# Rows scaled on GpSimd at the scatter, transposed by the expert jobs as they land, with an early table of seventeen jobs

## The diff under test

Gamma and beta are applied on GpSimd (`shape_rows`), one tile at a time, and the token's weight is multiplied in as the payload is filled. `weigh_rows` is gone: a job transposes the gathered rows themselves, and `send` takes the destination from them. The buffers for gathered rows grow from 6 to 12, and loads of rows and of weights are separate calls. The early table covers 12 tiles and 17 jobs; its count adds the pair that is not yet in the running total, and the first gather waits for the scatters of twelve tiles. The lists at the seam are laid anew on all engines, with filler matmuls in other places. The core of the diff, with the lists of TensorE and GpSimd:

```diff
-EARLY = 13
-EARLY_TILES = 10
-EARLY_LANES = 16
+EARLY = 17
+EARLY_TILES = 12
+EARLY_LANES = 32
...
             def turn_g(j):
...
-                after(pe, rows_ready, j)
-                pe.transpose(gT_ps, xw_sb[j % 3][:, :], ident).then_inc(g_turned, 1)
+                pe.wait_ge(l_job[j % ROW_RING], 16 * (j // ROW_RING + 1))
+                pe.transpose(gT_ps, g_sb[j % ROW_RING][:, 0:D], ident).then_inc(g_turned, 1)
...
             def count_early():
-                after(pe, total_ready, EARLY_TILES - 1)
+                after(pe, total_ready, EARLY_TILES - 3)
...
+                after(pe, both_ready, EARLY_TILES - 1)
                 mm(early_count_ps, ones_b, total_b[:, 0], stop=False)
-                mm(early_count_ps, ones_b, total_b[:, 1], start=False)
+                mm(early_count_ps, ones_b, total_b[:, 1], start=False, stop=False)
+                mm(early_count_ps, ones_b, both_b[:, 0], start=False, stop=False)
+                mm(early_count_ps, ones_b, both_b[:, 1], start=False)
...
             rank(12)
+            keep_warm(1, idle_bank)
             turn_a(15)
             route(14)
             cross_project(15)
+            keep_warm(6, ko_bank)
+            keep_warm(2, idle_bank)
+            keep_warm(3, idle_bank)
+            turn_xn(15)
+            keep_warm(4, idle_bank)
             turn_g(0)
+            route(15)
+            turn_g(1)
             gate_up(0)
-            turn_xn(15)
-            turn_g(1)
-            route(15)
+            turn_g(2)
+            turn_g(3)
             gate_up(1)
-            turn_g(2)
             down(0)
...
-            def weigh_rows(j):
-
-                k, m = j % RING, j % (2 * RING)
...
-                nc.vector.scalar_tensor_tensor(
-                    out=xp_sb[j % 2][:, :], in0=g_sb[k][:, 0:D], scalar=g_sb[k][:, D:D + 1],
-                    in1=norm_w[:, 0], op0=ALU.mult, op1=ALU.mult).then_inc(xp_ready, 1)
...
-                nc.vector.tensor_copy(meta[m][:, :], g_sb[k][:, D + 1:D + 2])
...
-                nc.vector.scalar_tensor_tensor(
-                    out=xw_sb[j % 3][:, :], in0=norm_w[:, 1], scalar=g_sb[k][:, D:D + 1],
-                    in1=xp_sb[j % 2][:, :], op0=ALU.mult, op1=ALU.add).then_inc(rows_ready, 1)
...
+            def shape_rows(t):
...
+                nc.gpsimd.tensor_tensor(xg_sb[:, :], xn_sb[t % ROWS], norm_w[:, 0],
+                                        ALU.mult).then_inc(scaled, 1)
...
+                nc.gpsimd.tensor_tensor(xb_sb[t % ROWS], xg_sb[:, :], norm_w[:, 1],
+                                        ALU.add).then_inc(shaped, 1)
...
             def fill_rows(t):
...
-                    nc.gpsimd.tensor_copy(
+                    nc.gpsimd.tensor_tensor(
                         pay[k][:, n, :, 0:D],
-                        xn_sb[(t + n) % ROWS].unsqueeze(1).broadcast_to([P, TOPK, D])).then_inc(pay_ready, 1)
+                        xb_sb[(t + n) % ROWS].unsqueeze(1).broadcast_to([P, TOPK, D]),
+                        top[:, n].unsqueeze(2).broadcast_to([P, TOPK, D]),
+                        ALU.mult).then_inc(pay_ready, 1)
...
-            x2_power(12)
-            line(12)
             scatter(8, 2)
-            x1_power(14)
-            values(15)
             scatter(8, 1)
             scatter(8, 3)
+            x2_power(12)
+            shape_rows(11)
+            x1_power(14)
+            shape_rows(12)
+            scatter(8, 0)
+            values(15)
             x2_power(13)
+            fill_rows(10)
             x1_power(15)
-            fill_rows(10)
-            scatter(8, 0)
             scatter(10, 0)
-            x2_power(14)
-            line(13)
-            fill_rows(12)
             scatter(10, 3)
             scatter(10, 1)
+            scatter(10, 2)
+            x2_power(14)
+            shape_rows(13)
...
             scatter(12, 2)
+            send(0)
+            send(1)
             scatter(14, 0)
             scatter(14, 2)
-            scatter(14, 1)
-            scatter(14, 3)
-            send(0)
-            send(1)
             send(2)
             send(3)
             send(4)
-            line(15)
             send(5)
+            scatter(14, 1)
+            scatter(14, 3)
             send(6)
...
 RING = 6
+ROW_RING = 12
 LOOK = 3
-FULL = 15
-EARLY_SENT = (192, 128)
+FULL = 19
+BY_ACT = 13
+EARLY_SENT = (192, 192)
```

More of the change, by code:

```diff
@@ L312, in decoder_layer @@
         gu_sb = [sb(f"gu_sb{k}", [P, 2 * F]) for k in range(RING)]
-        g_sb = [sb(f"g_sb{k}", [P, ROW]) for k in range(RING)]
+        g_sb = [sb(f"g_sb{k}", [P, ROW]) for k in range(ROW_RING)]
         gT_sb = [sb(f"gT_sb{k}", [P, P]) for k in range(3)]
@@ L463, in load_job, with load_weights @@
                     look_up(j)
-                after(sp, rows_ready, j - RING)
+                k = j % ROW_RING
+                after(sp, g_turned, j - ROW_RING)
+                if j >= ROW_RING:
+                    sp.wait_ge(y_out[(j - ROW_RING) % RING], 16 * ((j - ROW_RING) // RING + 1))
+                sp.dma_start(g_sb[k][:, :], slots[bass.ds(starts[j], P), :]).then_inc(l_job[k], 16)
+            def load_weights(j):
+                k = j % RING
+                after(sp, gu_done, j - RING)
                 at_row = starts.pop(j)
-                sp.dma_start(g_sb[k][:, :], slots[bass.ds(at_row, P), :]).then_inc(l_job[k], 16)
-                after(sp, gu_done, j - RING)
                 x = (at_row >> CAP_BITS) - (at_row >> (CAP_BITS + E_BITS))
@@ L473, in load_job @@
                              ).then_inc(l_gu[k], 16)
[L475 to L490, removed]
+            load_rows(0)
+            load_weights(0)
+            load_rows(1)
+            load_rows(2)
+            load_rows(3)
+            load_weights(1)
+            load_rows(4)
+            load_weights(2)
+            load_rows(5)
+            load_weights(3)
+            load_rows(6)
+            load_weights(4)
+            load_rows(7)
+            load_weights(5)
+            load_rows(8)
+            load_weights(6)
+            load_rows(9)
+            load_weights(7)
+            load_rows(10)
+            load_weights(8)
+            load_rows(11)
+            load_weights(9)
+            load_rows(12)
+            load_weights(10)
+            load_rows(13)
+            load_weights(11)
+            load_rows(14)
+            load_weights(12)
+            load_rows(15)
+            load_weights(13)
+            load_rows(16)
+            load_weights(14)
+            load_weights(15)
+            load_weights(16)
+            load_rows(17)
+            load_weights(17)
+            load_rows(18)
+            load_rows(19)
+            load_weights(18)
+            load_rows(20)
+            load_rows(21)
+            load_weights(19)
             for i in range(FULL, JOBS - 1):
-                load_job(i + 1)
+                if i + 3 < JOBS:
+                    load_rows(i + 3)
+                load_weights(i + 1)
             load_results(sp, mybir.EngineType.SP, 0, (0, 1, 2, 3, 4))
@@ L943, in _ @@
             down(5)
-            turn_table()
+            gate_up(7)
+            gate_up(8)
             down(6)
@@ L953, in _ @@
             gate_up(11)
-            gate_up(12)
-            turn_g(13)
             down(9)
             down(10)
+            turn_g(13)
+            turn_table()
+            gate_up(12)
             turn_g(14)
@@ L960, in _ @@
             turn_g(15)
+            down(11)
             gate_up(14)
-            down(11)
+            turn_g(16)
             down(12)
+            down(13)
+            gate_up(15)
+            turn_g(17)
+            gate_up(16)
+            down(14)
+            turn_g(18)
+            gate_up(17)
+            down(15)
+            turn_g(19)
+            down(16)
+            gate_up(18)
             for i in range(FULL, JOBS + 2):
@@ L1147, in _ @@
             turn_a(15)
-            carry(13)
+            turn_xn(15)
+            router_exp(14)
             turn_g(0)
-            router_exp(14)
-            turn_xn(15)
+            router_exp(15)
             turn_g(1)
-            router_exp(15)
             gate(0)
             turn_g(2)
+            turn_g(3)
             gate(1)
-            turn_g(3)
+            turn_g(4)
             gate(2)
-            turn_g(4)
             turn_g(5)
+            turn_g(6)
             gate(3)
-            turn_g(6)
+            carry(12)
+            carry(13)
             gate(4)
-            carry(14)
             turn_g(7)
             gate(5)
+            carry(14)
+            turn_g(8)
             gate(6)
-            turn_g(8)
             gate(7)
-            gate(8)
             turn_g(9)
             turn_g(10)
+            gate(8)
             gate(9)
@@ L1183, in _ @@
             gate(13)
+            turn_g(16)
             gate(14)
+            turn_g(17)
+            gate(15)
+            take_y(13)
+            gate(16)
+            turn_g(18)
+            take_y(14)
+            gate(17)
```

(167 more changed lines are left out.)

138 lines of the change are left out of this document (61 added, 77 removed).

## The computation

```python
xn = _layernorm(x, ln_gamma, ln_beta)                  # (x - mu) * rsqrt(var + eps) * gamma + beta
xf = xn.reshape(-1, D)                                 # 2048 x 128
logits = jnp.clip(xf @ router_w.T, -CLAMP, CLAMP)
probs = jnp.clip(softmax(logits), ROUTER_EPS, 1.0)
topk_p, topk_i = jax.lax.top_k(probs, 2)
dense_gate = zeros.at[arange(N)[:, None], topk_i].add(topk_p)
for eid in range(8):
    xe = xf * dense_gate[:, eid:eid + 1]
    gate, up = jnp.split(xe @ gate_up_w[eid].T, 2, axis=-1)      # 128 -> 2 x 256
    out = out + (jax.nn.silu(gate) * up) @ down_w[eid].T         # 256 -> 128
return x + out.reshape(B, S, D)
```

## The kernel as it stood

| what | value |
|---|---|
| median time, range | 251.58 us, 251.04 to 251.79 |
| the profiled execution: its time, its span | 251.89 us, 250.1 us |
| busy: TensorE, VectorE, ScalarE, GpSimd | 220.4, 187.4, 148.9, 128.1 us |
| mean granted TensorE clock | 0.956 |
| first transpose of a job on TensorE | 165.61 us |
| in one job on VectorE: first multiply, second multiply | 345 ns, 352 ns |
| GpSimd: indirect DMA to `slots`, mean, count | 1070 ns, 32 |
| GpSimd: indirect DMA to `results`, mean, count | 994 ns, 39 |
| GpSimd: 128x256 copy into the payload, mean, count | 420 ns, 16 |

### One profiled run, no edit

How to read it: one execution, slowest core, us unless ns; L and a number is a source line. 1 busy time by engine, 2 the same in 40 slices (tenths; PEclk the granted TensorE clock), 3 DMA queues, 4 the chain that set the end, 5 groups by cost and what they waited for, 6 DMA issues and landing times. The chain is left out here.

```text
span 250.1 us, 9539 instructions
## 1 busy us (share of the span) xinstructions
PE 220.4 (88%) x3357; PEld 184.2 (74%) x3360; DVE 187.4 (75%) x794; ACT 148.9 (60%) x349; POOL 128.1 (51%) x200
## 2 busy tenths in 40 slices
PE   8889999999999999999999998877998899899600
PEld 2677877887877877877877865556998799899500
DVE  2657677889889889888787986888795877667323
ACT  2365767877877877877877876525433355555300
POOL 1112213414536746847745455767477777656620
PEclk9999999999999999999999999985899999999955
DMA  7896999400000000000000000067766988776556
GB/s 221 242 346 265 413 409 405 185 3 4 3 25 14 11 26 16 11 24 19 24 11 16 12 13 26 24 202 229 211 193 201 268 277 239 237 253 205 181 174 171
DMA packets 24526, 36.31 MB, mean 145 GB/s; under 512 B 3726, under 2 KB 14225, under 8 KB 24224
## 3 DMA queue, kind: packets, MB, share of 16 engines
q1 hardware_dynamic: 20272, 29.98, 36.6%
q0 software_dynamic: 2272, 4.27, 4.9%
q10 hardware_dynamic: 1936, 1.46, 1.9%
HBM read 21.26 MB, written 14.89 MB: 145 GB/s over the span
## 5 line engine op out<-in xcount | busy, mean ns | idle before, releaser
L1918 POOL TENSOR_TENSOR rstd<-var,cst 128x1 f32<-128x1 f32 (+1 forms) x32 | 20.8, 650 | 69.0 <-DVE var L1316 49.4
L2019 POOL DMA_INDIRECT results<-y_sb,meta x39 | 38.8, 994 | 16.2 <-DVE xw_sb L1689 7.8
L506 PE MATMUL six<-gT_sb,gu_sb 128*128 128x128 f32 x312 | 44.2, 289 | 0.5 <-ACT gT_sb L983 0.4
L506 PEld LDWEIGHTS six<-gT_sb,gu_sb 128*128 128x128 f32 x312 | 40.1, 202 | 1.0 <-issue 0.6
L1977 POOL DMA_INDIRECT slots<-pay,slot_i x32 | 34.2, 1070 | 9.6 <-issue 5.6
L1103 ACT ACTIVATE jsilu<-six 128x256 f32<-128x256 f32 x39 | 15.0, 384 | 19.4 <-PE six L506 18.8
L506 PE MATMUL six<-downT_sb,hidT 128*128 x156 | 24.2, 282 | 1.6 <-DVE hidT L1672 1.5
L1672 DVE TENSOR_TENSOR hidT<-jsilu,six 128x256 f32<-128x256 f32 x39 | 16.2, 417 | 11.1 <-PE six L506 9.2
L1029 ACT ACTIVATE etanh<-six,xscale 128x1024 f32<-128x1024 f32 x16 | 17.8, 1114 | 8.5 <-PE six L506 8.5
L506 PEld LDWEIGHTS six<-downT_sb,hidT 128*128 128x128 f32 x156 | 20.7, 195 | 2.5 <-issue 2.3
L506 PEld LDWEIGHTS six<-wo_sb,oT_sb 128*128 128x128 f32 x128 | 15.5, 191 | 6.5 <-issue 6.5
(11 more groups left out here) (157 smaller groups left out, 526.6 us busy)
## 6 DMA issues: line engine op xcount, KB each, us to landing
gu_sb<-in_guT SPq DMA_DIRECT2D x39, 256.0 KB
slots<-empty_sb SPq DMA_DIRECT2D x16, 528.0 KB, 5.9
g_sb<-slots SPq DMA_DIRECT2D x39, 66.0 KB
ctxT_all<-in_ctxT SPq DMA_DIRECT2D x1, 1024.0 KB, 9.6
downT_sb<-in_downT SPq DMA_DIRECT2D x1, 1024.0 KB, 8.7
y_all<-results SPq DMA_DIRECT2D x4, 256.0 KB, 3.6
x_all<-in_x SPq DMA_DIRECT2D x2, 320.0 KB, 3.7
results<-y_sb,meta POOLq DMA_INDIRECT x39
```

The lines of the kernel that those rows point to most:

```text
L506: return pe.matmul(o, lhsT=l, rhs=r, start=start, stop=stop, **kw)
L1918: nc.gpsimd.tensor_tensor(dst, src, half[:, 0:dst.shape[1]], ALU.pow).then_inc(semaphore, 1)
L2019: nc.gpsimd.indirect_dma_start(results, bass.IndirectOffsetOnAxis(meta[j % (2 * RING)][:, 0:1].bitcast(I32), 0), y_sb[k][:, :], None, boun ...
```

## Timing with the edit

Slower: a run takes 2.0% more time than it did.

The changed kernel took 256.70 us (median; 255.44 to 258.35) against 251.69 us for the kernel before on the same chip: a ratio of 1.0203, 95% interval 1.0161 to 1.0244. It is slower by 2%. The profiled execution, the fastest of the four, took 255.44 us with a span of 253.6 us; that of the kernel before took 251.89 us.

A forecast was written before the change was run, and what follows sets the result against it. TensorE was taken to bound the kernel until 150 us, then the seam of router and jobs. TensorE's sum ended at 233.5 us, GpSimd's near 232; a 3.1 us gain with the 14 us tail kept gave 248.5 us (245.3 to 251.5).

The forecast's parts named there:

- one stream of 39 x 1.47 us on TensorE: Expert jobs on TensorE: 1.47 us each once they run freely; with 3.2 us of other work, 60.5 us from 168 us.
- seventeen early jobs: Seam of router and expert jobs: 17 jobs instead of 13 become independent of the last scatter; no separate size given.
- one block of 55 us: GpSimd after the seam: four scatters and 39 sends at 1.28 us, starting near 177 us and ending near 232.
- The sum: TensorE from job 0 near 168 us: 60.5 us of work, 3 idle and 2 for the clock, ending at 233.5 us.
- allowances for idle time and clock: TensorE behind job 0: 3 us for idle time and 2 us for a clock only partly kept.
- two floors: End of the jobs: TensorE at 233.5 us and GpSimd near 232; a gain of 3.1 us was taken between them.
- Job 0's start: First expert job on TensorE: near 168 us against 165.6 before, behind a first gather that should land near 165 us.
- GpSimd's price of 1 us a tile: GpSimd: two 128x128 operations a tile and a dearer fill add 1 us a tile, 5 us in the last lists.
- The clock: TensorE's granted clock, 0.50 to 0.81 between 165 and 180 us before; 2 us allowed for it being only partly kept.
- The tail behind TensorE: End of the kernel: the tail of 14 us stays.
- the lost VectorE multiplies: Each job's path: two multiplies of 0.35 us on VectorE are removed.
- strongest way to slower: Seam: later gather idles TensorE before job 0, clock falls, GpSimd's extra 5 us delay last scatters: 254 us; slower 0.14.

## Review

### Why the prediction was wrong

**The main cause.** After the change the loads for the second half of the 39 expert jobs come too late. The jobs run in two groups: those of the early table, and those that need the last scatter to `slots` and the final table (the gate). Rows and weights of all of them go through one queue in order, and two things hold that queue, one close behind the other. First, the destination moved into the buffer of gathered rows, so each load of rows waits until the results of the job twelve before it have landed; the queue stood still for 3.5 us at job 14. Second, the last scatter was issued at 191.90 us instead of 182.80, because GpSimd's list puts the scatters of job results ("sends") ahead of it. The first gather of the second group followed at 196.67 us instead of 186.91, 9.8 us later, and by an estimate four more early jobs cover only 4 x 1.47 = 5.9 us of that.

Two runs of the changed kernel show both holds. With 24 buffers for rows instead of 12 the first was gone and the second appeared: the queue waited 2.7 us for the last scatter and 2.1 us for the table, and the time was 1.0117 of the old one (1.0069 to 1.0165). With the last four scatters also put ahead of the sends and the final table made earlier, the queue waited for neither, TensorE never waited for weights, and the time was 1.0019 (0.9972 to 1.0066), although job 0 began 11 us later than in the old kernel. What scatters and table are worth each was not tried, nor both of them with 12 buffers. The old kernel with nothing but its last two scatters moved behind six sends took 1.0217 of its time (1.0115 to 1.0320), TensorE standing idle for 6.0 us: a late gate alone can cost as much.

**The step that failed.** The prediction took all jobs as one stream of 39 x 1.47 us on TensorE behind job 0, with 3 us of idle time, and had no term for a load that comes late. It counted seventeen early jobs as four more that are free of the last scatter, let GpSimd's scatters and sends run as one block of 55 us from 177 to 232 us, and never asked when, inside that block, the last scatter would come. The diff had the answer in plain sight: two sends ahead of the last pair's scatters and four more between them, at 1.28 us each. The profile before had a sign of it too: its chain that ended last goes through the last scatter (182.80 us, landed 3.22 us later) and the load of rows behind it, and the prediction read only TensorE's steps further on. The sends ran from 179.99 us to 243.2 us, not to 232.

The sum looks better than it is. It allowed 65.5 us from job 0 to TensorE's end, and 66.5 came (173.41 to 239.87). But with the loads freed the same stretch took 61.4 us (176.57 to 238.00), by one profiled execution each: about 5 us that the holds cost stood against allowances for idle time and clock that were not needed there. That the two nearly met is luck. Nor do two floors allow a gain between them: of the 233.5 us on TensorE and the 232 on GpSimd the later one counts, which is a gain of 2.2 us and not 3.1.

**Where the lateness shows.** The destination's move was not seen as a wait. With the change TensorE waited 2.2 us for weights between 190 and 236 us, and from job 17 to 30 a job cost 1.62 us, against 1.55 in the old kernel and 1.45 with the loads freed. Job 10 was already 3.0 us behind the old kernel's; the changed kernel kept this lateness to job 17 and was 4.3 us behind at job 38. With the loads freed, 6.4 us at job 10 shrank to 2.4 at job 38.

**Job 0's start: mis-sized, and without weight while the holds stand.** It was put near 168 us and came at 173.41, 5.4 of the 6.4 us by which the sum missed TensorE's end (233.5 against 239.87). Against the old kernel it was 7.8 us later: 2.7 us from a longer tile loop, whose cause stays open, 2.0 us more until the first gather, and 3.1 us from there to the first transpose, since TensorE's list has the fillers and the last tile's row ahead of it. But by job 4 only 2.15 us were left, and brought forward by 2.7 us, job 0 left the time at 1.0191 (1.0125 to 1.0257), as slow as the change itself; part of what it won was lost to a clock of 0.50 from 175 to 180 us. Once the loads are freed, the chain that ended last goes back to the first jobs, so job 0 might count there; that was not tried.

**What was right.** GpSimd's price of 1 us a tile, nearly: it is 0.53 + 0.46 us for the two operations and 0.19 us for the dearer fill (0.612 against 0.420 us), 1.18 us together. The clock was partly kept. The tail behind TensorE was 13.7 us (14 were put, 14.4 before). From job 0's first to job 38's first transpose the stretch shrank from 65.6 to 62.1 us; what share the lost VectorE multiplies have in that was not tried. The direction of the "strongest way to slower" was right too, with 254 us and with held-back scatters in it, but it began at job 0's idle and GpSimd's added work. Removing that work from the changed kernel left it at 1.018 (1.0071 to 1.0289). Adding it to the old kernel cost 0.66% (0.19 to 1.14).

### What to carry to other kernels

Where a stage starts early on part of its input, there are two gates, and the second is as much a part of the sum as the first: work out when the last producer is issued and compare it with how long the early work lasts. In a hand-laid list, an operation that many wait for goes ahead of operations that only hand results out, even when these are ready; here each send ahead of the last scatter held GpSimd for 1.28 us. When a field is read later than the rest of its buffer, the buffer lives longer, and an in-order load queue passes that wait on to all that stands behind it. Where two waits stand one behind the other, lifting the first only shows the second, and a trace names the first alone.

### What the runs showed of the hardware

Two VectorE products took longer beside a fill of the payload on GpSimd. After the change they ran at 167.65 us, 0.1 us behind the start of a fill; in the kernel before, at 164.13 us, the same two took 0.26 us:

```profile
167.65 1.11 DVE L1491 TENSOR_TENSOR scratch<-onehot,place 128x16 f32<-128x16 f32 x2
```

```profile
167.55 1.17 POOL L2012 TENSOR_TENSOR pay<-xb_sb,sorted_pr 128x256 f32<-128x256 f32 x2
```

The Trainium skill, in "SBUF — State Buffer", section "Who interferes with whom", says that VectorE and GpSimd share a pair of ports, that a VectorE instruction with two SBUF inputs contends with a GpSimd instruction that reads SBUF, and that whichever comes second is blocked fully. The trace agrees: 1.11 us instead of 0.26, over at 168.76 us, the fill at 168.72.

GpSimd also stood still for 2.66 us in the middle of the tile loop, at a scatter whose slots and payload were ready. The three lines are consecutive on its timeline:

```profile
69.58 0.62 POOL L1968 TENSOR_TENSOR vcb<-ctx_all,side_ok 128x256 f32<-128x256 f32 x1
70.14 0.25 POOL L1972 COPY vcb<-side_ok 128x32 f32<-128x32 f32 x1
73.05 1.22 POOL L2026 DMA_INDIRECT slots<-pay,slot_i  x1 [2.66 <-issue]
```

It is the kernel's first scatter. All seven kernels of this case with the two new GpSimd operations have such a stop there, of 2.31 us (the old kernel with them added) to 2.70 us (the changed one with 24 row buffers). The old kernel, the old one with its last scatters late, and the changed one without the two operations do not have it (at most 0.4 us). In the changed kernel the only packet that moved from 69 to 74 us was one of an instruction queue. The Trainium skill, in "Runtime: NRT & Kernel Launch", section "Instruction fetch mechanics", says that a sequencer fetches its instructions in blocks through a DMA queue of its own and that the cost of crossing a block is mostly hidden. If this stop is such a crossing, which the runs suggest and do not show, it was not hidden here. It is not what made the tile loop longer: the old kernel with the two operations added has the stop, and its tile 15 came 0.43 us later, while the changed kernel without them has no stop and ended the loop at 151.54 us.
